# Unread TensorE products of 440 columns in every layer of a four-layer graph network

## What was changed

The unread products now all read `keep[0]` (440 columns) instead of columns of `x`, and their number after each half of the sums is four in layer 0 (none before), three in layer 1 (of 440 columns instead of 512) and one in layer 3 (instead of six of 256). Layer 2 gets one after all its sums. In layers 1 to 3 one more stands between the transposes and the products that wait for ScalarE's copy; it writes a bank of products (psP), and in layers 2 and 3 the wait for VectorE to have read that bank's products of the group before moves ahead of it.

```diff
--- before.py
+++ after.py
@@ -552,11 +552,12 @@
             count(1)
             pe.wait_ge(kept, 2)
 
-            def spin(n):
+            def spin(n, bank=psT):
 
                 for _ in range(n):
-                    w = 512 if l == 1 else 256
-                    nc.tensor.matmul(psT[:, 512 - w:512], ident[:, :], x[:, 0:w], start=True, stop=True)
+                    nc.tensor.matmul(bank[:, 0:T], ident[:, :], keep[0][:, :], start=True, stop=True)
+
+            UNREAD = [(4, 4), (3, 3), None, (1, 1)]
 
             for l in range(4):
                 e = ed[l]
@@ -650,6 +651,7 @@
                     for m in range(4):
                         a = nc.tensor.transpose(psT[:, m * P:(m + 1) * P], outer[:, m * P:(m + 1) * P], ident[:, :])
                     a.then_inc(e["bandT"], 1)
+                    spin(1, psP[1])
                     pe.wait_ge(e["bandS"], g + 1)
                     if g:
                         pe.wait_ge(e["used"], g)
@@ -668,6 +670,9 @@
                             root_rows(g)
                         nc.tensor.transpose(psT[:, (k % 2) * P:(k % 2 + 1) * P], rows[k][:, :], ident[:, :])\
                             .then_inc(e["bandT"], 1)
+                        if g:
+                            pe.wait_ge(e["used"], (g - 1) * n + 1)
+                        spin(1, psP[0])
                         pe.wait_ge(e["bandS"], g + 1)
                         for m in range(2):
                             product(g, m)
@@ -678,13 +683,11 @@
                         if g:
                             upper_sums(g)
                             lower_sums(g)
+                            spin(1)
                     elif g:
                         for half in range(2):
                             sums(g - 1, half)
-                            if l == 1:
-                                spin(3)
-                            elif l == 3:
-                                spin(6)
+                            spin(UNREAD[l][half])
                 sums(GROUPS - 1, 0)
                 sums(GROUPS - 1, 1)
                 if l == 1:
```

## What the kernel has to compute

```python
edge_index = jnp.stack([src, dst])
h = jnp.maximum(_layernorm(x, axis=-1), 0.0)
x = x + _L0_gnn_ref(h, edge_index, edge_weight, ...)   # messages = h[src] * prob * weight
h = jnp.maximum(_layernorm(x, axis=-1), 0.0)
x = x + _L1_gnn_ref(h, edge_index, edge_attr_2, ...)   # sum over 4x4 hat functions of h[col] @ W[u, v]
h = jnp.maximum(_layernorm(x, axis=-1), 0.0)
x = x + _L2_gnn_ref(h, edge_index, edge_attr_8, ...)   # both directions, edge-made 16x8 weights, h @ Wr
h = jnp.maximum(_layernorm(x, axis=-1), 0.0)
x = x + _L3_gnn_ref(h, edge_attr_8, node_vec1, ...)    # 16x8x16 product of h[col] and the edge, silu, update
# in each layer: agg = segment_sum(messages, index, num_segments=N_NODES)
```

## Baseline

| | us |
|---|---|
| time, median of 3 | 4088.44 |
| time of the profiled execution | 4087.96 |
| span of the profiled execution | 4086.2 |

### One profiled run, no edit

The page is one execution under the profiler, slowest core; times in us unless marked ns, Lnnn a source line. Parts: engine busy times, 40 slices in busy tenths (PEclk is TensorE's granted clock), DMA queues, the critical chain, the costliest instruction groups (busy, mean ns, idle before and its releaser), DMA issues.

```text
span 4086.2 us, 32543 instructions
## 1 busy us (share of the span) xinstructions
PE 2294.9 (56%) x9574; PEld 1618.5 (40%) x9574; DVE 2769.6 (68%) x4107; ACT 1183.0 (29%) x2921; POOL 2718.9 (67%) x2767
## 2 busy tenths in 40 slices
PE   1200025545500000999997057777717999999998
PEld 1100014334300000666664046666505777774444
DVE  9991026666680000777777978998986777778898
ACT  1010023333430001445443344444413333330111
POOL 4777777777777777777772067766507777646776
PEclk6555567787755555999998578887858999999999
DMA  6011013333540000333334223333442333341110
GB/s 186 9 45 35 8 51 123 119 118 123 111 122 23 5 5 8 104 106 113 104 111 115 86 84 112 110 107 107 114 149 82 105 115 104 115 109 40 36 36 27
DMA packets 192790, 345.81 MB, mean 85 GB/s; under 512 B 81019, under 2 KB 159467, under 8 KB 164068
## 3 DMA queue, kind: packets, MB, share of 16 engines
q1 hardware_dynamic: 106128, 290.26, 19.4%
q0 software_dynamic: 81344, 21.38, 7.3%
q10 hardware_dynamic: 5140, 32.09, 2.0%
HBM read 66.26 MB, written 277.24 MB: 84 GB/s over the span
## 4 chain that ended last, share of the span: by engine, by line
PE 36%; POOL 32%; DVE 17%; issue 12%; ACT 1%; DMA 1%; SPq 1%; POOLq 0%; DVEq 0%
POOL rows L499 11%; PE psK L584 10%; PE psX L559 10%; POOL edges_by_dst L481 9%; POOL edges_by_src L481 9%; DVE natS L1224 6%; PE psK L580 5%; PE psX L735 5%; DVE work L1204 3%; PE psX L642 2%; PE psX L657 2%; POOL natD L523 1%; DVE work L1224 1%; ACT natD L859 1%; DVE h L1114 1%
## 5 line engine op out<-in xcount | busy, mean ns | idle before, releaser
L499 POOL DMA_INDIRECT rows<-table,rec x1760 | 1672.6, 950 | 925.9 <-issue 509.6
L584 PE MATMUL psK<-work 128*128 128x256 f32 x2640 | 767.9, 451 | 571.1 <-DVE work L1204 307.7
L584 PEld LDWEIGHTS psK<-work 128*128 128x128 f32 x2640 | 602.3, 235 | 725.1 <-issue 618.3
L845 ACT ACTIVATE work<-iota,rec 128x128 f32<-128x128 f32 x1760 | 536.3, 391 | 586.9 <-PE psK L584 353.0
L1224 DVE SCALAR_TENSOR_TENSOR natS<-natS,keep,psK 128x256 f32<-128x256 f32 x1069 | 513.7, 481 | 124.0 <-PE psK L580 52.0
L559 PE MATMUL psX<-x,ident 128*128 128x256 f32 (+1 forms) x1944 | 593.3, 450 | 0.0
L1204 DVE TENSOR_TENSOR work<-at_hi,psX 128x2048 f32<-128x2048 f32 x220 | 502.4, 2284 | 4.2 <-ACT psX L890 0.4
L481 POOL DMA_INDIRECT edges_by_dst<-natD,pos x391 | 374.6, 958 | 169.7 <-issue 127.0
L481 POOL DMA_INDIRECT edges_by_src<-natS,pos x391 | 374.3, 957 | 127.3 <-issue 127.3
L559 PEld LDWEIGHTS psX<-x,ident 128*128 128x128 f32 x1944 | 361.2, 190 | 136.8 <-issue 103.3
L735 PE MATMUL psX<-natD,work 128*128 128x512 f32 x784 | 349.4, 597 | 17.6 <-DMA work<-scan_by_column 9.5
(11 more groups left out here) (159 smaller groups left out, 2675.1 us busy)
## 6 DMA issues: line engine op xcount, KB each, us to landing
scan<-natS SPq DMA_DIRECT2D x110, 1024.0 KB, 4.0
scan<-natD SPq DMA_DIRECT2D x28, 1024.0 KB
scan_by_column<-work SPq DMA_DIRECT2D x28, 1024.0 KB
rows<-table,rec POOLq DMA_INDIRECT x1760
scan<-work SPq DMA_DIRECT2D x27, 1024.0 KB, 3.9
scan_by_column<-natS SPq DMA_DIRECT2D x27, 1024.0 KB, 4.4
table<-h ACTq DMA_DIRECT2D x28, 896.0 KB, 3.6
work<-scan SPq DMA_DIRECT2D x147, 128.0 KB, 2.1
```

The source lines that it names most:

```text
L499: pool.indirect_dma_start(out=rows[k][:, u * D:(u + 1) * D], out_offset=None, in_=table.ap(), in_offset=bass.IndirectOffsetOnAxis(ap=rec[k ...
L584: k = nc.tensor.matmul(psK[:, o:o + BW], lo, spread[par][:, o:o + BW], start=True, stop=True)
L845: a = S.activation(to[:, t * P:(t + 1) * P], iota1[:, :], ACT.Abs, bias=field(l, g % RING, LO[ORDER[l]])[:, t, :])
```

## A guess before measuring

TensorE's in-order program was taken to bound layers 1 and 3, VectorE layer 2, GpSimd layer 0. Gains of 37 + 28 + 22 = 87 us for layers 1, 3 and 2 gave 4001 us, range 3970 to 4045 us.

## On the chip

Run time went down by 2.5%.

The changed kernel takes 3986.39 us (median of eight, 3981.28 to 3991.84) against 4088.32 us; the ratio is 0.9753 (95% interval 0.9742 to 0.9763), so 102 us or 2.5% faster.

The account below looks back on a forecast made before the run.

Parts of the forecast that it names:

- Layer 1, forecast 37 us: Layer 1: three unread products shrink from 2.74 to about 2.35 us, a group from 10.89 to 10.2 us; about 37 us.
- the product in ScalarE's copy: Layer 1: the new unread product between transposes and products fills ScalarE's copy; no time was charged for it.
- Layer 3, forecast 28 us: Layer 3: period falls from 10.75 to at most 10.07 us, 37 us, reduced to 28 us for TensorE's idling and lower clock.
- four fifths of the unread time: Layer 3: four fifths of the unread products, 2.75 us twice a group, leave TensorE's program.
- Layer 2, forecast 22 us: Layer 2: VectorE bounds; two unread products in TensorE's idle time hold the clock higher for most groups; 22 us.
- the 10.56 us taken as VectorE's own period: Layer 2: 10.56 us between recurrences without waiting for TensorE, against 11.0 to 11.4 us on average.
- Layer 0, forecast nothing: Layer 0: eight unread products (6 us) and sums (3.5 us) stay just under GpSimd's 10.07 us; no gain.
- The case against: Layers 2 and 3: low clock delays sums half a microsecond and more on 110 groups, giving 4105 us; slower 0.06.

## Looking back

### Why the prediction was right

The forecast was 4001 us and the measured median is 3986.39 us. The main cause is what the forecast named. In layers 1 and 3 TensorE's in-order program, padded with unread products, was longer than the 10.0 to 10.1 us that GpSimd needs to issue a group's 8 gathers; the change brought it down to about that pace in layer 1 and below it in layer 3. In layer 2 two new unread products raised TensorE's clock, and the sums that VectorE waits for came sooner. With all unread products taken out, the kernel took 4018.09 us, 69 us under the 4087.22 us of before; with layer 2's two products as the only change it took 4051.94 us, 32 us under 4083.91. The two together make 101 of the measured 102 us. The forecast of 87 us was 5 us too high for layer 1 and too low for layers 2 and 3.

**Layer 1, forecast 37 us, measured 31.8.** The reasoning was three products of 440 columns in place of 512, 10.89 us down to 10.2 us a group in all 55 groups, with GpSimd's pace close behind. A steady group of the changed kernel did take 10.17 us. But only 45 of the 54 steps of the layer took 10.89 us before: the first seven and the last two took 90.0 us together, 8 us less than nine times 10.89, and that is what is missing. TensorE is still busy 419.25 of 420 us in the middle of the layer, and the two paces now lie so close that gathers, hidden behind TensorE before, make 72% of the chain; the first to last gather run at 10.14 us a group. That GpSimd is the floor is shown: with no unread product the layer took 584.4 us, against 586.3 us. The forecast read GpSimd's pace as 10.07 us from 457 issues; 17 of these place edges, and the 440 gathers of layer 0 run at 10.00 us a group.

**Layer 1, the product in ScalarE's copy.** The forecast counted it as filling a wait at no cost. That held (10.17 us a group), but it gives nothing either: with the products in ScalarE's copy taken out of layers 1 to 3, layer 1 took 587.2 us.

**Layer 3, forecast 28 us, measured 34.9.** The full step from 10.75 us to GpSimd's pace was 37 us; 9 us were taken off because TensorE, idle for a quarter of a group, was expected to fall to a clock like layer 2's 0.81. TensorE was idle that much (busy 433.70 of 565 us), but the clock was 0.93, and where it fell it cost nothing: with no unread products the granted clock was 0.83 and the layer took 577.3 us, as with them (577.0). TensorE itself waited for gathered rows there. The forecast also let four fifths of the unread time leave; three products of 440 columns stand for twelve of 256, so it was less than three fifths, which changed nothing because GpSimd's pace came first.

A low clock is not free in itself, though. With only the products in ScalarE's copy taken out, and those behind the sums kept, layer 3 took 584.4 us: the first half of the sums started at the low clock (3.40 us instead of 2.05), a group took 10.24 us, and TensorE's sums instead of the gathers made half of the chain. In the changed kernel groups that caught up with the gathers came as little as 8.9 us apart.

**Layer 2, forecast 22 us, measured 26.2 in the profiled run and 35.0 with the change in that layer alone.** The mechanism was right. In the middle of layer 2 VectorE's recurrence waited for the sums like this (us in total, times, longest; 42 groups) before, in the changed kernel, and with one more unread product at the end of a group:

```profile
DVE natS L1224 <- PE psK L584: 28.0, 32, 1.7
```

```profile
DVE natS L1227 <- PE psK L585: 9.2, 12, 1.7
```

```profile
DVE natS L1227 <- PE psK L585: 0.5, 1, 0.5
```

The layer's time falls with the granted clock of its middle stretch: 616.3 us at 0.81 without unread products, 605.6 and 605.4 us at 0.88 and 0.86 with one of the two, 593.6 us at 0.93 with both, 584.8 us at 0.98 with both in another run, 581.7 us at 0.99 with three. What the product in ScalarE's copy fills is the wait of TensorE for that copy, 37.7 us over 42 groups before and 6.6 us in the changed kernel:

```profile
PE psX L626 <- ACT natD L864: 37.7, 42, 0.9
```

```profile
PE psX L627 <- ACT natD L867: 6.6, 42, 0.2
```

The wait for VectorE's addition (L642 for L1296), 72.4 us over those groups, stays (68.2 us in the changed kernel). The wait for VectorE that moves ahead of this product was not tried by itself; the product at the end of a group, which moves no wait, gave half of the gain without it.

Two unread products a group as the only change raised the granted clock in the middle of layer 2 from 0.81 to 0.98. The Trainium skill (TensorE: Matmul & The Clock Gate, section "What's actually happening") says that the throttled clock is the default and activity releases it, and this case agrees. In the kernel before, a burst of TensorE in layer 2 starts slow after a wait of 1.74 us for VectorE; the sums in it took 5.63 us, against 3.62 us for the same sums at the full clock in the changed kernel:

```profile
2717.15 2.05 PE L642 MATMUL psX<-natD 128*128 128x128 f32 x8 [1.74 <-DVE x L1296]
2718.99 5.63 PE L584 MATMUL psK<-work 128*128 128x256 f32 x16
```

```profile
2656.35 3.62 PE L585 MATMUL psK<-work 128*128 128x256 f32 x16
```

Three windows of 2 us around it in the kernel before (stretch; PE, PEld, DVE, ACT, POOL busy; granted clock, DMA share, GB/s):

```profile
2714.00:2716.00 2.00, 1.41 (x8) 0.73 (x6) 1.86 (x5) 2.00 (x8) 1.02 (x2) 1.00 0.06 7
...
2718.00:2720.00 2.00, 2.00 (x9) 1.82 (x9) 1.82 (x6) 0.43 (x1) 1.39 (x3) 0.50 1.01 426
...
2724.00:2726.00 2.00, 1.10 (x8) 0.74 (x9) 1.26 (x3) 1.01 (x3) 1.23 (x2) 1.00 0.25 49
```

The clock goes from 1.00 to 0.50 and back within some 10 us. The Trainium skill (TensorE: Matmul & The Clock Gate, section "HAM oscillation — how this bites in real kernels") tells of bursts that start slow after each wait for a DMA. The trace shows the same, with a wait for VectorE in place of the DMA.

One step was mis-sized: the 10.56 us taken as VectorE's own period, with no wait for TensorE, still held a wait of 0.17 us for a slow product and about as much ahead of the recurrence, and at the full clock a group takes 10.24 us, so there was more to gain than forecast. The row between the two recurrences that the forecast read:

```profile
2708.75 1.42 DVE L1277 TENSOR_REDUCE psX<-natD 128x64 f32<-128x576 f32 x2 [0.17 <-PE psX L642]
```

Not all 55 groups had it to gain, either: the first 40 steps from group to group took 11.08 us on average before, nine of the last ten only 10.3.

**Layer 0, forecast nothing, measured +0.6 us.** Eight unread products raise its clock from 0.76 to 0.98 and change no time, because GpSimd sets the pace. The estimate that they just fit was right, and the margin is thin: with twelve the layer took 687.4 us, 116 more, 84 of them up to the last gather, behind which GpSimd goes on. The kernel took 4072.97 us then, and most of the gain was gone.

**The case against** said that a lower clock in layers 2 and 3 would delay the sums. In the changed kernel it did not come to that: layer 3's clock fell to 0.93 with the gathers still last, and layer 2's rose. That it can happen is shown by the 584.4 us of layer 3 without the products in ScalarE's copy, 7 us and not the half microsecond a group that was feared.

So the unread products have two different values in one kernel. In layer 2, where VectorE waits for sums, two a group are worth 32 us; in layers 0, 1 and 3, where GpSimd sets the pace, all can be left out at no loss: with those of layer 2 alone the kernel took 3991.88 us, ratio 0.9764 beside 0.9753 for the whole change. What stays open is why the profiled execution of the changed kernel is 13 us above the median. The same two products in layer 2 gave 593.6, 593.7 and 584.8 us in three traces, at clocks of 0.93, 0.94 and 0.98, so part of it may be where the clock falls in that layer. One kernel differed like that from run to run: with the unread products in ScalarE's copy added to the counts of the kernel before, eight of ten runs took 4078 to 4082 us at a mean granted clock of 0.79 and two took 4060 us at 0.80.

### What to carry to other kernels

Before adding work to keep TensorE's clock up, find out which engine sets the period of that stage: here such work paid only in the layer where VectorE waited for TensorE's products and TensorE had idle time to hold it. Where TensorE itself or GpSimd sets the period, take the filler out and look whether the time stays: a low granted clock cost nothing here as long as the loop through TensorE, run at that clock, stayed shorter than the pace of the slowest other engine. Taking out a part can be worse than taking out all: in layer 3 the products behind the sums without the one in ScalarE's copy gave 584.4 us, none at all 577.3. When filler is used, compare TensorE's program at the full clock with the pace of the slowest other engine, because a few products too many make TensorE the bound (twelve a group instead of eight cost layer 0 116 us).

### What the runs showed of the hardware

TensorE's clock fell in layer 2 of the kernel before with no longer waits there than 1.7 us for VectorE's addition and 0.9 us for ScalarE's copy, in a group of about 11 us. Filling the 0.9 us with one product of 440 columns (three take 2.38 us) was enough to move the granted clock from 0.81 to 0.86, and one such product more at the end of the group to 0.93 in one trace and 0.98 in another. The gathers' cost was very even: 8 of them took 9.99 to 10.03 us on average, first to last gather, in layers 0 and 3 of every run in which GpSimd set their pace, whatever TensorE's clock was.
